# Two transposes moved by two slots in a two-layer attention kernel, and the first loads counted apart

**Trace summary.** How to read it: one execution, slowest core, us unless ns; L and a number is a source line. 1 busy time by engine, 2 the same in 40 slices (tenths; PEclk the granted TensorE clock), 3 DMA queues, 4 the chain that set the end, 5 groups by cost and what they waited for, 6 DMA issues and landing times.

```text
span 1745.4 us, 30954 instructions
## 1 busy us (share of the span) xinstructions
PE 1397.2 (80%) x9750; PEld 1025.4 (59%) x9750; DVE 1174.7 (67%) x3585; ACT 927.8 (53%) x3110; POOL 981.3 (56%) x1432
## 2 busy tenths in 40 slices
PE   5999859999797769998898876758999865667665
PEld 3666537888464547777676645436887643444443
DVE  2344421000346987588887779998778999999993
ACT  4787745444376646555545554434655544444441
POOL 4777763221665676554554676556545665555552
PEclk8999989999788879998898988878999877777788
DMA  6000035786100313463344100033674100000000
GB/s 220 10 19 19 31 129 182 260 271 227 44 10 10 112 41 121 134 214 114 129 132 139 33 17 12 4 117 110 217 238 147 54 23 3 10 12 4 10 4 6
DMA packets 56934, 156.62 MB, mean 90 GB/s; under 512 B 14946, under 2 KB 36052, under 8 KB 43604
## 3 DMA queue, kind: packets, MB, share of 16 engines
q1 hardware_dynamic: 53700, 147.30, 25.5%
q0 software_dynamic: 3072, 7.34, 1.4%
HBM read 140.20 MB, written 14.42 MB: 89 GB/s over the span
## 4 chain that ended last, share of the span: by engine, by line
PE 38%; DVE 29%; POOL 14%; issue 8%; ACT 5%; POOLq 4%; DVEq 2%; DMA 0%; ACTq 0%
DVE rest L1162 13%; PE mb L808 9%; PE mb L801 8%; DVE tops L1170 8%; POOL etile L1004 6%; PE sc L654 4%; PE tb L663 3%; POOL rden L1011 2%; POOLq L1012 2%; PE mb L715 2%; PE mb L709 2%; DVE tops L1149 2%; DVE tops L1150 1%; PE mb L677 1%; PE sc L808 1%
## 5 line engine op out<-in xcount | busy, mean ns | idle before, releaser
L1004 POOL TENSOR_TENSOR etile<-etile,rden 128x375 f32<-128x375 f32 x448 | 355.2, 814 | 56.8 <-issue 30.1
L1162 DVE MATCH_REPLACE8 rest<-tops,rest 128x375 f32<-128x375 f32 x672 | 353.0, 533 | 0.0
L1170 DVE MAX8 tops<-rest 128x8 f32<-128x375 f32 x672 | 332.9, 537 | 0.0
L1030 POOL TENSOR_TENSOR etile<-etile,rest 128x375 f32<-128x375 f32 x224 | 216.6, 989 | 196.5 <-DVE rest L1162 196.4
L663 PEld LDWEIGHTS tb<-ident,etile 128*125 128x125 f32 x1344 | 201.0, 208 | 163.2 <-issue 129.9
L663 PE MATMUL tb<-ident,etile 128*125 128x128 f32 x1344 | 263.4, 318 | 28.6 <-ACT pT L874 20.1
L874 ACT ACTIVATE pT<-tb 125x384 f32<-125x384 f32 x448 | 212.9, 497 | 71.2 <-PE tb L663 70.7
L1146 DVE TENSOR_REDUCE top<-sc 128x2 f32<-128x750 f32 x112 | 104.5, 935 | 186.7 <-PE sc L654 185.3
L654 PE MATMUL sc<-kT,qs 32*128 32x375 f32 x512 | 132.4, 596 | 82.6 <-ACT etile L847 34.4
L844 ACT ACTIVATE etile<-sc,negm 128x375 f32<-128x375 f32 x224 | 128.4, 590 | 93.2 <-POOL negm L999 92.7
L847 ACT ACTIVATE etile<-sc,negm 128x375 f32<-128x375 f32 x224 | 128.5, 574 | 92.2 <-POOL negm L999 91.0
(11 more groups left out here) (228 smaller groups left out, 2461.7 us busy)
## 6 DMA issues: line engine op xcount, KB each, us to landing
w<-in_w SPq DMA_DIRECT2D x100, 1024.0 KB, 5.1
ctxT<-in_ctxT SPq DMA_DIRECT2D x32, 375.0 KB, 3.0
b<-in_b SPq DMA_DIRECT2D x50, 128.0 KB, 4.3
xrow<-tile_rows SPq DMA_DIRECT2D x50, 128.0 KB, 4.4
tile_out<-yrow SPq DMA_DIRECT2D x50, 128.0 KB, 5.0
tile_rows<-w SPq DMA_DIRECT2D x3, 768.0 KB, 12.8
out_x<-out_row SPq DMA_DIRECT2D x16, 112.0 KB, 1.9
X<-in_x SPq DMA_DIRECT2D x1, 1680.0 KB, 10.3
```

The costliest lines, as they stand in the source:

```text
L1004: pool.tensor_tensor(e[:], e[:], rden[layer][:, s:s + 1].broadcast_to([P, KEYS]), ALU.mult)\
L1030: pool.tensor_tensor(e[:], e[:], rest[(g + i) % RESTS][:], ALU.subtract)
L1162: ins = dve.match_replace(z[:], top[:, 8 * r:8 * r + 8], z[:] if r else e[:], 0.0)
L1170: linked(dve.max(tops[:, s + i, 8 * r + 8:8 * r + 16], rest[(g + i) % RESTS][:]))
```

**Starting point.**

- median of three runs: 1738.11 us
- profiled execution: 1747.2 us, its span 1745.4 us
- TensorE matmul busy: 1397.2 us (80%)
- VectorE busy: 1174.7 us (67%)
- GpSimd busy: 981.3 us (56%)
- ScalarE busy: 927.8 us (53%)

**Reference program.**

```python
def _L1_ffn_ref(x, expert_sel, keys, values, route_scale):
    sel_logits = jnp.einsum('btd,ed->bte', x, expert_sel)
    sel_probs = jax.nn.sigmoid(sel_logits)
    # K = 4 of 16 experts, each with 64 inner columns
    _, sel_index = jax.lax.top_k(sel_probs, K)
    sel_val = jnp.take_along_axis(sel_probs, sel_index, axis=-1)
    sel_val = sel_val / jnp.clip(sel_val.sum(-1, keepdims=True), 1e-09)
    sel_val = sel_val * route_scale
    scores_all = jax.nn.relu(jnp.einsum('btd,edh->bteh', x, keys))
    values_all = jnp.einsum('bteh,ehv->btev', scores_all, values)
    ...
    out = (selected * sel_val[..., None]).sum(axis=2)

x = x + jnp.tanh(g_xattn[0]) * _L0_xattn_ref(_layernorm(x), ctx_1024, ctx_1024, ...)
x = x + jnp.tanh(g_ffn[0]) * _L0_ffn_ref(_layernorm(x), ...)     # 8 experts, 2 a row
x = x + jnp.tanh(g_xattn[1]) * _L1_xattn_ref(_layernorm(x), ctx_1024, ...)
x = x + jnp.tanh(g_ffn[1]) * _L1_ffn_ref(_layernorm(x), ...)
```

**Patch.** In PLAN, HWT0 and HWT1 move from slots 0 and 1 of the next batch to slot 2, and VAL from slot 2 to slot 3; the steps after the last batch go on to slot 3 for it. REST_R's middle entry goes from 1 to 0. The first layer's key weights and key bias get a semaphore of their own; the stage K0 of batch 0 goes from the sixth to the second of the preparing steps, and the wait for the other first loads, with the tanh of the gates and two small VectorE operations behind it, moves from ahead of all steps to the preparing slot 9.

```diff
--- before.py
+++ after.py
@@ -77,13 +77,13 @@
 PLAN = (
     {0: ("XB", "Q1"), RANKED: ("K1","RANK",), 4: ("LN1Q",), 5: ("LN2Q",), 7: ("O", "V01","LN1F"), 8: ("LN2F", "XQ"),
      9: ("V2",), 10: ("XN","Q0"), 11: ("GATE",), 12: ("K0",), 13: ("GATE2", "BO", "BOX")},
-    {0: ("Q1", "HWT0"), 1: ("HWT1", "K1"), 2: ("XB", "VAL"), 7: ("O", "V01"), 8: ("LN1F", "V2"), 9: ("LN2F",),
+    {0: ("Q1",), 1: ("K1",), 2: ("HWT0","HWT1","XB"), 3: ("VAL",), 7: ("O", "V01"), 8: ("LN1F", "V2"), 9: ("LN2F",),
      10: ("XN", "LN1Q"), 11: ("KEYS0", "SEL", "LN2Q"), 12: ("KEYS1", "K0", "XQ"), 13: ("PICK", "Q0", "BO", "BOX")},
 )
 
-PREP_SLOTS = ((4, 5, 8, 9, 10, 12, 13), (10, 11, 12, 13))
+PREP_SLOTS = ((4, 12, 5, 8, 9, 10, 13), (10, 11, 12, 13))
 NO_BANK = ("LN1Q", "LN2Q", "LN1F", "LN2F", "GATE2", "PICK", "XB", "BASE0", "PUT", "ROWS", "GET", "ADD")
-REST_B, REST_R = 1, (11, 1, 1)
+REST_B, REST_R = 1, (11, 0, 1)
 
 TENSOR = {"Q1": 7, "Q0": 7, "K0": 14, "K1": 14, "V01": 20, "V2": 10, "PV0": 14, "PV1": 14, "O": 10, "XN": 4, "XQ": 4,
           "GATE": 5, "RANK": 11, "KEYS0": 19, "KEYS1": 19, "SEL": 4, "HWT0": 6, "HWT1": 6, "VAL": 37}
@@ -114,6 +114,10 @@
 
     def finish(self, layer):
         return self.at[layer] is not None and 1 <= self.at[layer][0] <= BATCH
+
+    def settles(self):
+
+        return self.at[0] == (-1, 9)
 
     def begins(self, layer):
         return self.at[layer] == (-1, PREP_SLOTS[layer][0])
@@ -172,7 +176,7 @@
         for slot in range(SLOTS):
             yield n, slot
     for n in range(BATCH, BATCH + 2):
-        for slot in range(SLOTS if n == BATCH else (RANKED + 1, 3)[layer]):
+        for slot in range(SLOTS if n == BATCH else (RANKED + 1, 4)[layer]):
             yield n, slot
 
 
@@ -453,6 +457,7 @@
         w0_landed = sem("w0_landed")
         wr_landed = sem("wr_landed")
         x0_landed = sem("x0_landed")
+        wk_landed = sem("wk_landed")
         xr_landed = sem("xr_landed")
         ctx_landed = [sem(f"ctx_landed{l}") for l in both]
         zeros_ready = sem("zeros_ready")
@@ -523,11 +528,10 @@
                 loads[which] += 1
 
             sp.dma_start(ctxT[0][:], io["ctxT"][0]).then_inc(ctx_landed[0], 16)
-            for k in "kv":
-                load(0, w[0, k][:], io[f"w{k}0"])
-            load(0, bias[0, "k"][:], io["bk0"])
+            sp.dma_start(w[0, "k"][:], io["wk0"]).then_inc(wk_landed, 16)
             sp.dma_start(X[:, 0, :], io["x"][:, 0, :]).then_inc(x0_landed, 16)
-            for k in "qo":
+            sp.dma_start(bias[0, "k"][:], io["bk0"]).then_inc(wk_landed, 16)
+            for k in "qvo":
                 load(0, w[0, k][:], io[f"w{k}0"])
             for k in "qv":
                 load(0, bias[0, k][:], io[f"b{k}0"])
@@ -814,6 +818,8 @@
                 if turns.widen(step):
                     pe.wait_ge(s_used[0], BATCH * SLOTS)
                 if step.begins(0):
+                    pe.wait_ge(wk_landed, 32)
+                if step.settles():
                     pe.wait_ge(w0_landed, 16 * N_FIRST)
                 if step.begins(1):
                     pe.wait_ge(wr_landed, 16 * N_REST)
@@ -873,8 +879,7 @@
                     dst = pT[layer][:].rearrange("p t (a q) -> p t a q", a=2)[:, :, :, at:at + P // 2]
                 act.activation(dst, src, ACT.Copy).then_inc(t_copied[k], 1)
 
-            act.wait_ge(w0_landed, 16 * N_FIRST)
-            act.activation(tgates[:], gates[:], ACT.Tanh).then_inc(gates_ready, 1)
+            act.wait_ge(wk_landed, 32)
 
             def run(layer, stage, arg):
                 if stage in NO_BANK:
@@ -953,6 +958,9 @@
                 for layer in (1, 0):
                     if step.tiles(layer) and step.odd(layer):
                         exps(step, layer)
+                if step.settles():
+                    act.wait_ge(w0_landed, 16 * N_FIRST)
+                    act.activation(tgates[:], gates[:], ACT.Tanh).then_inc(gates_ready, 1)
                 if step.even(1) and (step.tiles(1) if step.slot(1) > 2 else step.finish(1)):
                     total(serial(step, 1, 4))
                 for layer, stage, arg in step.todo(True):
@@ -1125,10 +1133,6 @@
                     rows = slice(32 * j, 32 * j + 32)
                     dve.tensor_copy(own[rows, 2 + i:3 + i], own[rows, head:head + 1])
             dve.drain()
-            dve.wait_ge(w0_landed, 16 * N_FIRST)
-            fold_bq(0)
-            dve.wait_ge(gates_ready, 1)
-            dve.tensor_tensor(groute[:], tgates[:, 3:4], route[:], ALU.mult)
             dve.wait_ge(x0_landed, 16)
 
             def row(b):
@@ -1347,6 +1351,11 @@
 
             for step in program():
                 turns.widen(step)
+                if step.settles():
+                    dve.wait_ge(w0_landed, 16 * N_FIRST)
+                    fold_bq(0)
+                    dve.wait_ge(gates_ready, 1)
+                    dve.tensor_tensor(groute[:], tgates[:, 3:4], route[:], ALU.mult)
                 if step.begins(1):
                     dve.wait_ge(wr_landed, 16 * N_REST)
                     fold_bq(1)
@@ -1362,7 +1371,7 @@
             dve.wait_ge(out_stored, 16 * BATCH)
 
 
-N_FIRST = 4 + 3 + 1 + 2 + 2 + 1
+N_FIRST = 3 + 2 + 1 + 2 + 2 + 1
 N_REST = 4 + 3 + 1 + 3
```

**Predicted.** VectorE was taken to set the pace from 1100 us, with TensorE waits costing most from 680 to 1100. Start 4 + wait 12 - crowding 2 = 14 us faster, so 1724 us, between 1708 and 1741.

**Effect.** Run time went down by 1.3%.

The changed kernel takes 1716.51 us (median of four runs, 1714.99 to 1718.61) beside 1740.53 us for the kernel before (four runs, 1732.89 to 1744.91). The ratio is 0.9867, with a 95% interval of 0.9832 to 0.9901: 24 us, or 1.3%, faster. The profiled spans are 32 us apart (1745.4 and 1713.3), since the profiled execution before was 7 us slower than its median and the one after 1.5 us faster. So effects are sized by the timed runs, and the traces are used to say where.

The account below looks back on a forecast made before the run.

Parts of the forecast that it names:

- The wait for the inner rows: Second layer: TensorE's 45.7 us stand at the first transpose goes; a quarter to a third of it gained, 12 us.
- Where it pays: A TensorE wait costs most from 680 to 1100 us; from 1100 us VectorE sets the pace, idle only 47 us.
- The crowding of slots three and four: Values' product and both transposes crowd these slots, expert units shift, second group starts a step earlier: 2 us taken off.
- the strongest way to the other side: Fourth slot's product and a unit ahead of fifth slot's scores: VectorE idle 1.5 us in 16 batches, 1758 us; slower 0.12.
- The start: First layer's start: keys' work done behind the loads, first scores near 17 us; 5 us less, counted as 4.
- The table load: At the start: a little taken off the 5 us gain for a table load, leaving 4.
- The earlier second group: Second group starts a step earlier; no net cost seen in the rows, within the 2 us taken off for changed order.

**Why the prediction was right in direction and short in size.**

**The main cause of the outcome** is the move of three stages together: both transposes out of the first pair of slots, and the values' product one slot later. Alone this took the kernel to 1720.85 us, 0.9894 of before, about 18 of the 24 us (interval 14 to 23). Neither half is enough: with the transposes moved and the product left in slot 2 the kernel took 1742.77 us, 1.0009 of before.

**The wait for the inner rows.** The prediction saw TensorE stand 45.7 us for the weighed inner rows and took a quarter to a third of it, 12 us, as the worth of the move. It was right that the wait is worth far less than its sum: with the wait taken away and the slots left as they were the kernel took 1730.67 us, 0.9952 of before, 8 us (4 to 13). The 12 us were mis-sized both ways, too much for the wait (8) and too little for the move (18), because the wait was the only thing counted. Ahead of slot 2's scores there were also the transposes' own 1.5 us of TensorE and, in the pair looked at, 1.3 us for a PSUM buffer in turn, against a VectorE that was waiting for those scores. The move of the slots therefore gained about 10 us more than the removal of the wait. In the traces 9.2 us of that lie in the rounds of batches 2 to 6 (393.4 us without the wait, 384.2 with the slots moved) and 0.9 behind (537.1 and 536.2). How these 9 us split between the transposes' own time and the buffer is read from one pair's timeline and not isolated by a run.

**Where it pays.** The prediction put the gain where TensorE is full, between 680 and 1100 us, and little behind. The place is right, but for a reason that is mostly another, so that this agreement is in part luck. Of the 45.7 us of waits only 6.5 lie in that stretch, in two batches; 23.9 lie between 1100 and 1640 us and 15.3 behind. In the round of batch 3 the kernel before has no wait for the inner rows at all. There the removal of the wait saved nothing (69.9 us in its trace and in that of the kernel with the start alone changed, whose slots are those of before), and the move of the slots saved 3.1 us (66.8). In that of batch 4, which has one of 2.2 us, it took 73.3 us with the slots as before, 72.9 without the wait and 69.7 with the slots moved. What the move takes out of the first pair there is work and a buffer's turn more than a wait. In a late round without expert units it is the wait: 61.2 us, 60.6 without it, 60.5 with the slots moved.

**The crowding of slots three and four.** The prediction took 2 us off for shifted work, and named as the strongest way to the other side that the values' product would delay the scores behind it, up to 1758 us. This step failed: no net cost is seen, as the slots alone (18 us) and the start (about 5) leave 1 of the 24 us. The product's new place isn't a cost but a condition of keeping the gain: left in slot 2 behind the transposes, it made VectorE wait 39.4 us in 15 batches, where before it had been 12.6 us in 3, as it needs ScalarE's eviction of the transposed rows first and VectorE must have its result in the middle of a selection. The prediction counted TensorE's load in a slot and never asked when VectorE takes the result.

**The start.** Predicted 4 us, with the first scores near 17 us. They start at 14.43, 2.9 us behind the last load where 5 were reckoned, and the shift that stays is about 5 us in the trace. What was gained beyond that went to the clock: with the start alone changed the first reduction came 6.4 us earlier and the second only 5.0, since the score products between them took 1.62 us at a granted clock of 0.50 in place of 0.90 us at 1.00. The timed ratio of that kernel, 0.998 (0.9952 to 1.0009), is too wide to size it. The slots and the start together took 0.9865 of before and the slots alone 0.9894, which is 5 us again, with intervals that overlap. The table load that the prediction took 1 us off for is there, 1.28 us at 8.82 us, but it ends before the last load lands at 11.5 and costs nothing. The Trainium skill (ScalarE: Activation LUTs, "What ACT_TABLE_LOAD costs") gives about 1283 ns for the load and about 1380 ns of drain. The trace agrees on the load, 1.28 us, and shows no drain of that length behind it: the next operation of ScalarE starts 1.30 us after the load started.

**The earlier second group.** The prediction counted it within the 2 us of crowding. With that one number changed alone the kernel took 1741.94 us, 1.0011 of before; the changed kernel with the number put back took 1717.04 us beside 1716.51. It shortened a standstill of the second layer from 25.0 to 14.5 us, and later rounds gave that back. The list of steps alone, which shows two standing steps fewer, had suggested a gain of 8 to 14 us; it was wrong to price a step by its place and not by what becomes of its work.

**What to carry to other kernels.**

A stage that waits on an in-order engine costs its wait, its own work and its turn in the buffers, all charged to whatever the pacing engine needs next from that queue: count all three when moving it. Split the sum of its waits by stretch before giving any of it a price, as a wait that lies in another stretch than the gain can't be its cause. When a producer moves later, its consumer on the pacing engine has to move with it; ask where that engine takes the result, and put something to do in between. A standstill that a schedule removes is only worth what doesn't come back as work beside later, fuller steps.

**What the runs showed of the hardware that was not expected.**

The granted clock of TensorE differed between executions over the same work. The round of batch 3 took 72.0 us at a granted clock of 0.91 before, and 69.9 us at 0.98 in the kernel with the start alone changed, whose slots and units there are the same:

```profile
794.50:866.50 72.00, 63.74 (x429) 49.58 (x429) 60.22 (x188) 39.11 (x137) 35.38 (x50) 0.91 0.40 131
```

```profile
785.00:854.90 69.90, 59.59 (x429) 47.25 (x429) 60.00 (x187) 38.95 (x137) 35.38 (x50) 0.98 0.41 136
```

Both have 429 matrix instructions; TensorE was busy for 4.2 us more in the first. The rounds of batches 2 to 6 together took 404.9 us at 0.90 before:

```profile
702.30:1107.20 404.90, 342.01 (x2410) 259.86 (x2410) 324.98 (x998) 218.56 (x759) 230.63 (x322) 0.90 0.30 98
```

With the start alone changed they took 397.1 us at 0.93, and the rounds of batches 7 to 14 took 540.4 us in both. So 7.8 us between two traces of the same work lie where TensorE is full and none where VectorE sets the pace, and the trace of the kernel before is the wrong one to size an edit by in the first of these stretches. The kernel before ranged from 1731 to 1748 us over 29 runs. The changed kernel's four runs lay within 4 us and the four of the kernel before beside them within 12, too few to say that the change made it steadier.
